# An adaptive-norm transformer layer with routed experts: the shared feed-forward part computed in the last stage, routed rows fetched by a gather

**Profiler page.** One profiled execution on the slowest core, in us unless ns is written; L12 is line 12 of the kernel. 1 busy time (PEld: TensorE's weight loads), 2 busy tenths in 40 slices (PEclk: granted clock), 3 DMA queues, 4 the chain that ended last, 5 costly groups with the idle time before them and its releaser, 6 DMA issues. The chain is left out here.

```text
span 1777.5 us, 35146 instructions
## 1 busy us (share of the span) xinstructions
PE 1340.6 (75%) x8739; PEld 832.0 (47%) x8759; DVE 1396.1 (79%) x4457; ACT 755.3 (42%) x1720; POOL 711.7 (40%) x792
## 2 busy tenths in 40 slices
PE   3999958888888888888889845688888865677500
PEld 2666634454444544545455424566665643444300
DVE  4777669999999999999999946688888853443268
ACT  1444435555555555555555521233333333555400
POOL 3455512222222222222222223455555553777746
PEclk8999989999999999999999977799899987988855
DMA  8955453334333243333333227533333114333276
GB/s 252 235 188 186 146 137 83 83 88 107 87 78 89 77 112 78 87 85 82 83 87 89 77 69 165 173 118 114 113 114 113 62 39 122 106 99 104 76 222 208
DMA packets 166036, 205.83 MB, mean 116 GB/s; under 512 B 22224, under 2 KB 125872, under 8 KB 165872
## 3 DMA queue, kind: packets, MB, share of 16 engines
q1 hardware_dynamic: 116048, 147.31, 30.4%
q10 hardware_dynamic: 38384, 36.53, 6.6%
q0 software_dynamic: 11568, 21.58, 4.2%
HBM read 129.17 MB, written 81.18 MB: 118 GB/s over the span
## 5 line engine op out<-in xcount | busy, mean ns | idle before, releaser
L771 ACT ACTIVATE att_prob<-att_t 128x512 f32<-128x512 f32 (+3 forms) x1024 | 405.2, 436 | 386.1 <-PE att_t L704 384.9
L704 PE MATMUL att_t<-ident,att_shifted 128*128 128x128 f32 x2560 | 409.9, 283 | 106.9 <-DVE att_shifted L657 83.0
L646 DVE CUSTOM_DVE_ANT_0 att_scaled<-att_s,att_table 128x512 f32<-128x512 f32 (+3 forms) x1024 | 463.3, 478 | 17.6 <-PE att_s L692 17.2
L657 DVE TENSOR_SCALAR att_shifted<-att_scaled,att_top 128x512 f32<-128x512 f32 (+3 forms) x1024 | 430.3, 450 | 0.0
L625 POOL TENSOR_SCALAR_AFFINE_SELECT att_prob<-att_prob 128x512 f32<-128x512 f32 x256 | 157.9, 641 | 628.9 <-ACT att_prob L771 628.9
L704 PEld LDWEIGHTS att_t<-ident,att_shifted 128*128 128x128 f32 x2560 | 293.9, 142 | 223.3 <-ACT att_prob L771 133.5
L692 PE MATMUL att_s<-att_K,att_Q 96*128 96x512 bf16 (+3 forms) x1024 | 250.3, 306 | 15.0 <-DMA att_K<-k_d 15.0
L716 PE MATMUL att_o<-att_prob,att_V 128*32 128x512 f32 (+3 forms) x2048 | 197.6, 460 | 2.2 <-POOL att_prob L625 2.2
L1013 POOL DMA_INDIRECT region_d<-feed_rows,feed_place x128 | 124.5, 973 | 152.3 <-ACT feed_rows L1324 120.5
L1437 POOL DMA_INDIRECT routed_d<-exp_y,exp_ids x156 | 152.6, 978 | 73.9 <-issue 42.1
L692 PEld LDWEIGHTS att_s<-att_K,att_Q 96*128 96x128 bf16 x1024 | 84.0, 98 | 154.9 <-issue 136.4
(11 more groups left out here) (152 smaller groups left out, 1808.0 us busy)
## 6 DMA issues: line engine op xcount, KB each, us to landing
ctx_d<-att_ctxT ACTq DMA_DIRECT2D x64, 256.0 KB, 2.0
q_d<-proj_part SPq DMA_DIRECT2D x32, 384.0 KB, 2.5
k_d<-proj_part SPq DMA_DIRECT2D x32, 384.0 KB, 2.6
att_Q<-q_d SPq DMA_DIRECT2D x64, 192.0 KB, 3.0
att_K<-k_d SPq DMA_DIRECT2D x64, 192.0 KB, 3.4
exp_rows<-region_d ACTq DMA_DIRECT2D x39, 258.0 KB, 2.9
x<-in_x SPq DMA_DIRECT2D x16, 512.0 KB, 4.2
att_Q<-q_d SPq DMA_DIRECT2D x64, 128.0 KB, 2.9
```

Source lines behind the costliest of these rows:

```text
L646: last = nc.vector.tensor_tensor_reduce(scaled[:, r, c:c + w], s_ps[r][:, c:c + w], table[:, g, h, N - w:N], 1.0, 0.0, ALU.mult, ALU.max, ...
L657: last = nc.vector.tensor_scalar(shifted[:, r, c:c + w], scaled[:, r, c:c + w], 0.0, top[:, r, i:i + 1], ALU.max, ALU.subtract)
L704: last = nc.tensor.transpose(t_ps[u % 2][:, c:c + P], shifted[:, u % SLOTS, c:c + P], ident[:, :])
L771: nc.scalar.activation(out, src, ACT.Exp).then_inc(exped, 1)
```

**Timings so far.**

- median of 3 runs: 1777.1 us (1772.12 to 1777.49)
- profiled execution: 1779.22 us, span 1777.5 us
- mean granted TensorE clock: 0.906
- PE, DVE, ACT, POOL busy: 75%, 79%, 42%, 40%
- HBM over the span: 118 GB/s

**Reference program.**

```python
# x [16, 512, 256] f32; 16 heads of 16; 8 experts, 2 per token, hidden width 352
mod = (silu(c) @ wmod).reshape(16, 6, 1, -1)
sa, ca, ga, sb, cb, gb = (mod[:, i] for i in range(6))
ga, gb = (sign(g) * maximum(abs(g), 0.25) for g in (ga, gb))
h = layernorm(x) * (1 + ca) + sa
x = x + ga * (attention(h) @ Wo + bo)        # causal, relu scores times a distance rate, softmax
h = layernorm(x) * (1 + cb) + sb
# feed-forward of each batch:
scores = sigmoid(h @ gate_w.T)
sel = top_k(scores + expert_bias, 2)
routed_in = (h[token] * score).astype(bf16)                      # one row for each of the 2 choices
routed = (square(relu(routed_in @ w_up[e].T)) @ w_down[e].T)     # bf16
shared = square(relu(h @ shared_w_up.T)) @ shared_w_down.T       # f32
x = x + gb * (routed[choice 0] + routed[choice 1] + shared)
```

**Modification.** The shared feed-forward part leaves `feed`: `expand`, `contract`, the squares on ScalarE, and the gating and the addition on VectorE go. h, turned, is stored to DRAM for each batch instead. `merge` loads it, computes the shared part, adds the two routed rows by products with an identity matrix into the same accumulators, and then gates and adds x on VectorE. In `feed` the bias comes in as a product of one row of ones with `ga * bo`, x is added where the sum is taken from PSUM, the attention's accumulators are doubled, and the modulation is eight scalar_tensor_tensor operations in two passes, in place of four tensor_scalar and two wide tensor_tensor operations. `experts` stores each tile in place with one plain transfer from SyncE's queue; each token's slot in that order is computed there on VectorE, and GpSimd gathers rows by it in `merge`, eight indirect transfers for each batch. Rows no longer carry their token's number.

```diff
+                def store_turned(b, s):
+                    sp.wait_ge(S["hT"], b * KD + KD)
+                    sp.dma_start(dram["hT"][b], hT[:, s, :, :]).then_inc(hT_out[s], 16)
...
-                    nc.gpsimd.tensor_tensor(gabo[:, s, :], ga[:, s, :], bo[:, :], ALU.mult).then_inc(S["gabo_done"], 1)
-                    if later(b, 2):
-                        pool.wait_ge(S["x1"], (b - 1) * 2)
+                        pool.wait_ge(S["ao_done"], (b - 1) * 2)
                     nc.gpsimd.tensor_tensor(Wog[:, s, :, :], Wo[:, :, :],
                                             ga[:, s, :].unsqueeze(1).to_broadcast([P, KD, D]), ALU.mult
                                             ).then_inc(S["wog_done"], 1)
-                    pool.wait_ge(S["gabo_done"], b + 1)
-                    nc.gpsimd.tensor_tensor(xb[:, s, :, :], x[:, s, :, :],
-                                            gabo[:, s, :].unsqueeze(1).to_broadcast([P, T, D]), ALU.add
-                                            ).then_inc(S["xb_done"], 1)
...
-                    dve.wait_ge(S["xb_done"], b + 1)
+                    dve.wait_ge(ld0[s], (b // 2 + 1) * 32)
                     for m in range(2):
                         dve.wait_ge(S["ao_done"], b * 2 + (m + 1))
-                        nc.vector.tensor_tensor(X_all[:, bass.ds(b * T + 2 * m, 2), :], ao[m][:, :, :],
-                                                xb[:, s, 2 * m:2 * m + 2, :], ALU.add).then_inc(S["x1"], 1)
+                        nc.vector.tensor_tensor(X_all[:, bass.ds(b * T + 2 * m, 2), :], ao[s][m][:, :, :],
+                                                x[:, s, 2 * m:2 * m + 2, :], ALU.add).then_inc(S["x1"], 1)
...
                 def modulate(b, s):
+                    dve.wait_ge(ld2[s], (b // 2 + 1) * 16)
+                    if later(b, 1):
+                        dve.wait_ge(S["h"], b * T)
+                    for t in range(T):
+                        nc.vector.scalar_tensor_tensor(out=xm[:, t, :], in0=X_all[:, b * T + t, :],
+                                                       scalar=mv[:, s, t, 0:1], in1=mod2[:, s, 0, :],
+                                                       op0=ALU.subtract, op1=ALU.mult).then_inc(S["centred"], 1)
                     dve.wait_ge(S["rstd"], b + 1)
-                    if later(b, 1):
-                        dve.wait_ge(S["xm"], b)
+                    hold(dve, S["centred"], b * T + T)
+                    if later(b, 2):
+                        dve.wait_ge(S["rows"], (b - 1) * (2 * T))
                     for t in range(T):
-                        nc.vector.tensor_scalar(xn[:, t, :], X_all[:, b * T + t, :], mv[:, s, t, 0:1],
-                                                rstd[:, s, t:t + 1], ALU.subtract, ALU.mult).then_inc(S["xn"], 1)
-                    dve.wait_ge(ld2[s], (b // 2 + 1) * 16)
...
-                    nc.vector.tensor_tensor(xm[:, :, :], xn[:, :, :], mod2[:, s, 0, :].unsqueeze(1).to_broadcast(
-                        [P, T, D]), ALU.mult).then_inc(S["xm"], 1)
...
-                    nc.vector.tensor_tensor(h[:, s, :, :], xm[:, :, :], mod2[:, s, 1, :].unsqueeze(1).to_broadcast(
-                        [P, T, D]), ALU.add).then_inc(S["h"], 1)
+                        nc.vector.scalar_tensor_tensor(out=h[:, s, t, :], in0=xm[:, t, :],
+                                                       scalar=rstd[:, s, t:t + 1], in1=mod2[:, s, 1, :],
+                                                       op0=ALU.mult, op1=ALU.add).then_inc(S["h"], 1)
...
+                    nc.vector.tensor_copy(keep["place"][:, bass.ds(b * (2 * T), 2 * T)],
+                                          posf[:, :, :].rearrange("p c t -> p (c t)")).then_inc(S["own"], 1)
...
+                dve.wait_ge(S["w_in"], 48)
+                nc.vector.tensor_tensor(gabo[:, :, :], ga_all[:, :, :], bo[:, :].unsqueeze(1).to_broadcast([1, B, D]), ALU.mult).then_inc(S["gabo_done"], 1)
...
                             for k in range(KD):
-                                last = nc.tensor.matmul(ao[m][:, t2, :], CT[:, s, k, t * P:(t + 1) * P],
-                                                        Wog[:, s, k, :], start=(k == 0), stop=(k == KD - 1))
+                                nc.tensor.matmul(ao[s][m][:, t2, :], CT[:, s, k, t * P:(t + 1) * P],
+                                                 Wog[:, s, k, :], start=(k == 0), stop=False)
+                            last = nc.tensor.matmul(ao[s][m][:, t2, :], one[:, :], gabo[:, b, :], start=False, stop=True)
                         last.then_inc(S["ao_done"], 1)
...
                     if nxt:
                         attention_out(b + 1, 1 - s)
                     router(b, s)
-                    expand(b, s)
                     rank(b, s)
-                    contract(b, s)
                     if nxt:
                         turn(b + 1, 1 - s)
...
+                def step(k, r, follow):
+                    hold(sp, S["y"], (k + 1) * (T // 2))
+                    sp.dma_start(dram["done"][bass.ds(k * BIG, BIG), :].rearrange("(t p) c -> p t c", p=P),
+                                 y[:, r, :, :]).then_inc(sent[r], 16)
+                steps(sp, step)
...
-                def step(k, r, follow):
-                    for t in range(T):
-                        if t % 2 == 0:
-                            hold(pool, S["y"], k * (T // 2) + (t // 2 + 1))
-                        pool.indirect_dma_start(
-                            out=dram["routed"], out_offset=bass.IndirectOffsetOnAxis(
-                                ap=ids[:, r, t:t + 1], axis=0), in_=y[:, r, t, :], in_offset=None
-                            ).then_inc(sent[r], 16)
-                steps(pool, step)
...
                     dve.wait_ge(S["tp"], k + 1)
-                    if later(k, RING):
-                        dve.wait_ge(sent[r], (k // RING) * (16 * T))
                     v.tensor_copy(xT[:, r, :, :], tp[r % 2][:, :, :]).then_inc(S["xT"], 1)
-                    v.tensor_copy(ids[:, r, :], rows[:, r, :, D:ROWW].bitcast(U32)).then_inc(S["ids"], 1)
...
+                place = keep["place"]
+                link(v.tensor_scalar(gap[:, :], tiles[:, :], float(BIG), float(-CAP), ALU.mult, ALU.add))
+                link(v.tensor_tensor(over[:, :, :], place[:, :].unsqueeze(2).to_broadcast([P, B * 2 * T, E - 1]),
+                                     start[:, 1:E].unsqueeze(1).to_broadcast([P, B * 2 * T, E - 1]), ALU.is_ge))
+                link(v.tensor_tensor(overn[:, :, :], over[:, :, :],
+                                     gap[:, 0:E - 1].unsqueeze(1).to_broadcast([P, B * 2 * T, E - 1]), ALU.mult))
+                link(v.tensor_reduce(shift[:, :], overn[:, :, :], AX.X, ALU.add))
+                link(v.tensor_tensor(keep["slot"][:, :], place[:, :], shift[:, :], ALU.add))
                 steps(dve, step)
...
+            @block.gpsimd
+            def _(pool):
+                for b in range(B):
+                    r = b % RING
+                    if b >= RING:
+                        pool.wait_ge(summed, (b - RING + 1) * 2)
                     for c in range(2):
-                        sp.dma_start(routed[:, r, c, :, :], dram["routed"][bass.ds(b * N + c * (B * N), N), :
-                                                                           ].rearrange("(t p) d -> p t d", p=P)
-                                     ).then_inc(r_in[r], 16)
-                    sp.dma_start(gb[:, r, :], dram["rows"][b, 1:2, :].partition_broadcast(P)).then_inc(r_in[r], 16)
-                for r in range(RING):
-                    load(r, r)
-                with sp.Fori(1, B // RING) as i:
-                    for r in range(RING):
-                        load(i * RING + r, r)
+                        for t in range(T):
+                            pool.indirect_dma_start(
+                                out=routed[:, r, c, t, :], out_offset=None, in_=dram["done"],
+                                in_offset=bass.IndirectOffsetOnAxis(
+                                    ap=slot[:, (b * 2 + c) * T + t:(b * 2 + c) * T + t + 1], axis=0)
+                                ).then_inc(picked[r], 16)
...
+            @block.tensor
+            def _(pe):
+                def expand(b):
+                    pe.wait_ge(hT_in[b % 2], (b // 2 + 1) * 16)
+                    for m, (c, size) in enumerate(HT):
+                        if b:
+                            pe.wait_ge(relued, (b - 1) * M + (m + 1))
+                        for k in range(KD):
+                            last = nc.tensor.matmul(hp[m][0:size, :], supT[:, k, c:c + size], hT[:, b % 2, k, :],
+                                                    start=(k == 0), stop=(k == KD - 1))
+                        last.then_inc(hidden, 1)
+                def contract(b):
+                    bank = sum_ps[b % 2]
+                    if b >= 2:
+                        pe.wait_ge(gate, (b - 1) * 2)
+                    pe.wait_ge(squared, b * M + M)
```

(132 more changed lines are left out.)

185 lines of the change are left out of this document (53 added, 132 removed).

**Outcome.** The kernel now needs 2.4% more time.

| | before | after |
|---|---|---|
| median | 1776.9 us (4 runs, 1772.1 to 1777.5) | 1819.2 us (4 runs, 1817.2 to 1822.3) |
| ratio to before | | 1.0245 (95%: 1.0221 to 1.0270) |
| profiled execution, span | 1779.2, 1777.5 us | 1817.2, 1815.4 us |
| granted TensorE clock | 0.906 | 0.882 |

A forecast was written before the change was run, and what follows sets the result against it. The prediction took TensorE to carry feed's step before and a chain through VectorE after, with TensorE's moved work setting merge. From 1777 us, feed -27, experts -48 and merge +132 gave 1834 us, range 1790 to 1872 us.

The forecast's parts named there:

- the +132 us: Merge: grows from about 82 us to 214 us, as TensorE takes the shared part and identity products over the eight gathers.
- a step of 20.5 us in place of 22.2 us: Feed: once the shared part leaves, turn, attention output, statistics, routing and modulation form a chain of 20.5 us with handovers.
- 27 us in all: Feed: gain of about 1.7 us in each of 16 steps, about 27 us.
- TensorE's 10.9 us: Feed: expand 5.5 us and contract 5.4 us leave each of 16 steps, but time falls by less.
- 8.5 us were forecast: Feed: attention output 5.7 us plus half as much for the bias products, 8.5 us.
- the first work after a pause is slow: Feed: after a pause of 2.94 us attention output takes 0.35 us an instruction; contract in full flow takes 0.23 us.
- -48 us: Experts: plain store gains 44 us, the drain falls by about 8 us, slot arithmetic costs 4 us; together -48 us.
- the transposed copy waits for the scatters' completion: Experts: wait of 2.86 us in one tile; with a plain store a tile takes about 4.0 us, not 5.1 us.
- 12.6 us a batch: Merge: shared part 5.5 + 5.4 us and identity products about 1.7 us a batch on TensorE, 202 us in all.
- 12 us for filling and draining: Merge: filling and draining add 12 us to the 202 us of the batches, giving 214 us.
- The terms of 5.5 and 5.4 us for the shared part: Merge: TensorE time a batch for expand, 5.5 us, and contract, 5.4 us.
- the 1.7 us for the identity products: Merge: sixteen bf16 identity products a batch on TensorE take about 1.7 us.

**Why the prediction was right, and where its terms were off.**

The forecast was a slower kernel, 1834 us in 1790 to 1872 us. Measured were 1819.2 us, 42 us above the kernel before, where 57 us were forecast.

**The main cause.** `merge` grew from 80.2 to 201.2 us, and the other stages gave only 83.1 us back (16.5 us up to `experts`, 66.6 us in it). In `merge` two loads lie over each other: TensorE's shared part with the identity products, 11.2 us a batch, and eight gathers on GpSimd, 10.1 us a batch. TensorE is the longer and sets the stage's end, as was forecast; but either alone makes the stage long. With the shared products left out it still took 175.1 us; with the gathers replaced by plain transfers it took 203.2 us. The prediction put the +132 us down to the shared part, and named the gathers only as hidden under it. As an attribution that fails: 95 of the 121 us are there as soon as the gathers are, and with the gathers in place the shared part adds 26 us to the stage (174.5 to 200.5 us). GpSimd's price for an indirect transfer did not fall with the change: 1.29 us a scatter in `experts` before, 1.26 us a gather in `merge` after. It was moved from a stage of 218 us into one of 80 us.

**What each part costs.** Each step is told by its ratio to the kernel before. The two-pass modulation alone gave 0.9917, 14 us less. The exchange of scatter for gather then gave 1.0052, 24 us more (65 us less in `experts`, 94 us more in `merge`). The shared part's move into `merge` made it 1.0167 (21 us more by the medians), and the bias as a row product in place of GpSimd's additions 1.0245 (8 us more by the medians). The last step is small, but the intervals of the two ratios (1.0136 to 1.0199 and 1.0221 to 1.0270) do not meet. The order matters: without the gathers, the move of the shared part took the kernel from 1760.3 to 1879.7 us, 119 us in place of 21 us. That move also brought the identity products along; they take about 0.9 us of the 11.2 us a batch, 14 us in all, and the difference is 98 us.

**Feed.** Forecast was a step of 20.5 us in place of 22.2 us and 27 us in all, since TensorE's 10.9 us leave a step that is then a chain through VectorE. The chain is there as forecast: the usual step was 20.6 us, in place of 22.7 us. Two terms were off. The step of before was read too short, from a count of operations in 200 us; from start to start it is 22.2 to 23.2 us. And two of the steps after took 25.6 and 26.0 us, 10.4 us more than two usual ones, so that the stage gave 16.5 us. Those two are steps at the low clock throughout: attention output with the bias rows took 12.5 us in one of them (1251.9 to 1264.4 us), and 7.7 us in a usual step, where 8.5 us were forecast. The forecast had said that the first work after a pause is slow; it had no term for a step that never gets fast.

**The clock's share.** In `feed` (1150 to 1400 us) the granted clock fell from 0.92 to 0.65, between the levels of 1.2 and 2.4 GHz. TensorE now pauses 4.8 us for the routing mask and 3.4 us for h in a step (means from 1150 to 1400 us), where it had paused once, 3.2 us. With idle products in these pauses the clock was 0.92, the turn 1.09 us in place of 1.96 us, the step 19.8 us and the kernel 1799.9 us, 19 us faster for doing more. The Trainium skill, "TensorE: Matmul & The Clock Gate", in the section "HAM oscillation — how this bites in real kernels", says of a kernel whose bursts of matmuls are parted by waits for DMA that such a wait sends the clock back to its low level, so that each next burst starts slow. The trace agrees, for waits on VectorE: after a pause of 3.44 us the first four attention instructions took 1.91 us, later ones 1.13 us. What `feed` gave less than forecast, 10.5 us, goes with the clock: it is the length of the two steps at the low level, and with the pauses filled the first tile of `experts` started 34.3 us earlier than in the kernel before, where 27 us were forecast and 16.5 us measured. But that a step loses so little of its 10.9 us is mainly the chain's: even at 0.92 turn, attention output, statistics, routing and modulation take 19.8 us. The shared part had therefore been nearly free in `feed`: with the gathers in `merge` and the bias on GpSimd, putting it back into `feed` cost 4.6 us in 16 steps there, and the clock stood at 0.95.

**Experts.** Forecast were -48 us, measured -66.6 us. The reading was right, that the transposed copy waits for the scatters' completion: without them it waits for nothing. Behind that wait lay GpSimd, which needed 5.1 us for a tile's four scatters. A tile takes 3.7 us ((1603.3 - 1462.7)/38, by the first and last turn) in place of 5.0 us, where 4.0 us were forecast: 50 us in place of 44 us. The arithmetic of the slots, 3.9 us on VectorE in the first tile, is in that mean, where the forecast had set 4 us beside it. And from the last turn to the first transfer of `merge` it takes 10.9 us in place of 27.3 us, 16 us where 8 us were forecast.

**Merge.** Forecast were 12.6 us a batch and 12 us for filling and draining, measured 11.2 us and 22 us (201.2 - 16 x 11.2). The terms of 5.5 and 5.4 us for the shared part came out as 5.1 us (1708.9 to 1714.1 us) and 5.2 us (twice 2.6 us from 1714.06 to 1716.66 and from 1717.09 to 1719.69 us), and the 1.7 us for the identity products as 0.9 us. Filling is long because TensorE waits for the weights of the shared part until 1622.1 us and runs its first 24 instructions in 13.58 us, 12 later ones in 5.32 us. The errors of the stages, +11 us in `feed`, -19 us in `experts` and -11 us in `merge` (measured less forecast), add up to -19 us by the spans; by the medians the forecast was 15 us too high. That it came so near is in part luck, since the errors of the stages have different signs.

**What to carry to other kernels.**

Cut the timeline at the stages and compare each stage's length before and after; before moving work, ask of the receiving stage how much longer its slowest engine gets. Two moves into the same stage on different engines can hide each other: here the second of them cost 21 us with the first in place and 119 us without it, so that all four combinations had to be timed. An engine's busy time in a stage says little of what its removal gives: 10.9 us of TensorE work a step were worth 0.3 us a step here (4.6 us in 16), since a chain through VectorE set the step and the clock fell from 0.95 to 0.65. Of a combined change, time the parts alone: the two-pass modulation by itself made the kernel 0.8% faster and was buried under the rest.

**What the hardware showed that was not expected.**

In these traces VectorE and GpSimd hold each other up for about the length of an instruction, even where VectorE's is tiny. A cast of 128x8 takes 0.17 us alone, and in the changed kernel a median of 1.30 us, as it meets GpSimd's product of 1.25 us that scales the output weight in most steps:

```profile
L1083 DVE CAST feed_whichf<-feed_which x16: 170/1303/1649, 1099.6 to 1427.9; 128x8 f32<-128x8 uint32 x16
```

(Minimum, median and maximum in ns.) In the `merge` of before, the gating on VectorE and the addition on GpSimd took turns:

```profile
L1644 DVE TENSOR_TENSOR merge_gated<-merge_both,merge_gb 128x1024 f32<-128x1024 f32 x16 | 49.9, 3119 | 0.6
L1659 POOL TENSOR_TENSOR merge_o<-X_all,merge_gated 128x1024 f32<-128x1024 f32 x16 | 48.0, 3000 | 34.8 <-DVE merge_gated L1644 34.8
```

3.1 us for an operation whose size takes VectorE 1.23 us elsewhere. The Trainium skill, "SBUF — State Buffer", section "SBUF: two separate sides", calls the port pair that the two share an exclusive lock, held for a whole instruction by whichever starts first, where VectorE's operation runs in a two-port mode or has two SBUF inputs and GpSimd's reads SBUF. The trace agrees for the two operations of `merge`, of which VectorE's has two SBUF inputs: 3.1 us is its own 1.2 us and about 2 us of waiting beside GpSimd's addition. The scalar_tensor_tensor form of two SBUF tiles is no way around it: beside GpSimd's 4.3 us four of them took 6.16 us, where they take 1.67 us alone.
